# A graph-network stack: the order of work at the start of the attention heads and at the end of the last layer

### What is the reference?

```python
def _L2_gnn_ref(flow_x, graph, Wh, bh, W_out, b_out):
    def gat_layer(x, graph, W, b):
        h = x @ W
        s = jnp.einsum('bnd,bmd->bnm', h, h) * graph
        s = jnp.where(s == 0.0, NEG_INF, s)
        a = jax.nn.softmax(s, axis=2)
        return jnp.einsum('bnm,bmd->bnd', a, h) + b
    heads = jax.vmap(lambda W, b: gat_layer(flow_x, graph, W, b))(Wh, bh)
    ...
    x = jax.nn.leaky_relu(cat, negative_slope=0.01)
    out = gat_layer(x, graph, W_out, b_out)
    return jax.nn.leaky_relu(out, negative_slope=0.01)

def _L3_gnn_ref(X, A, W):
    A_td = A + jnp.eye(n, dtype=A.dtype)
    dinv = jax.lax.rsqrt(jnp.sum(A_td, axis=1))
    A_hat = dinv[:, None] * A_td * dinv[None, :]
    H = jnp.einsum('bmd,nm->bnd', X, A_hat)
    return jnp.einsum('bnd,kd->bnk', H, W)
...
h = jnp.maximum(_layernorm(x, axis=-1), 0.0)
x = x + _L2_gnn_ref(h, adj, ...)
h = jnp.maximum(_layernorm(x, axis=-1), 0.0)
x = x + _L3_gnn_ref(h, adj, L3_gnn_W)
```

### What was edited?

In the heads, the scores of step 0 are issued before the last octet is gathered, and those of step 1 right after it; the last octet's gathers use banks 2 to 5, so that banks 0 and 1 can hold the early scores. The exponentials of step 0 stand between the copies of the last octet on ScalarE. The exponentials of the first half of step 1 stand ahead of the copy of step 0's first transposes. Seven `unread` matmuls go. In the output head, the values of the third pair of tiles move to later places, the first half's sums are copied out and transposed back one tile earlier, and five `unread` matmuls go. In the last layer, the scaling of the first half's projected rows moves from VectorE (one operation) to ScalarE (four operations, one a tile), the second half's transposes and projection each stand a piece earlier among the adjacency pieces, and VectorE loads the flag before the last sum and not behind it.

```diff
+        LAST_OCT = len(SETS) * (OCTS - 1)
+        def gather_bank(u):
+            return u % 6 if u < LAST_OCT else 2 + u - LAST_OCT
...
 # TensorE, gathered(u)
                     elif u >= 6:
-                        eng.wait_ge(q_["xc_s"] if u % 2 == 0 else q_["xc_v"], (u - 6) // 2 + 1)
+                        before = u - 6 if u < LAST_OCT else u - 4
+                        eng.wait_ge(q_["xc_s"] if u % 2 == 0 else q_["xc_v"], before // 2 + 1)
...
-                for o in range(OCTS):
-                    for s in range(len(SETS)):
-                        gathered(len(SETS) * o + s)
-                    if o >= 1:
-                        for i in range(2):
-                            neighbours_turned(2 * (o - 1) + i)
...
                     if s == 0:
                         eng.wait_ge(v_["rep"], T)
-                        eng.wait_ge(q_["xc_s"], len(SETS) // 2 * OCTS - 1)
-                        eng.wait_ge(q_["xc_v"], len(SETS) // 2 * OCTS - 1)
+                        eng.wait_ge(q_["xc_s"], 4)
+                        eng.wait_ge(q_["xc_v"], 4)
+                    if s == 1:
+                        eng.wait_ge(q_["xc_s"], LAST_OCT // 2 + 1)
+                        eng.wait_ge(q_["xc_v"], LAST_OCT // 2 + 1)
...
-                scores(0)
+                for o in range(OCTS):
+                    if o == OCTS - 1:
+                        scores(0)
+                    for s in range(len(SETS)):
+                        gathered(len(SETS) * o + s)
+                    if o >= 1:
+                        for i in range(2):
+                            neighbours_turned(2 * (o - 1) + i)
+                scores(1)
                 for i in range(2):
                     neighbours_turned(2 * (OCTS - 1) + i)
                 for s in range(STEPS + 1):
-                    if s == 1:
-                        unread(3, 5)
                     if s >= 1:
                         weights_turned(s - 1, 1)
-                    if s + 1 < STEPS:
+                    if s >= 1 and s + 1 < STEPS:
                         scores(s + 1)
-                    if s == 0:
-                        unread(4, 4)
-                    elif s == STEPS - 1:
+                    if s == STEPS - 1:
...
 # ScalarE
                 for o in range(OCTS):
-                    for u in range(len(SETS) * o, len(SETS) * (o + 1), 2):
+                    for i in range(2):
+                        u = len(SETS) * o + 2 * i
+                        if o == OCTS - 1:
+                            weights(0, i)
                         eng.wait_ge(q_["gathered"], u + 1)
...
-                for s in range(STEPS + 1):
+                for s in range(1, STEPS + 1):
                     if s < STEPS:
                         weights(s, 0)
-                    if 1 <= s <= STEPS:
-                        weights_turned(s - 1, 1)
+                    if s == 1:
+                        weights_turned(0, 0)
+                    weights_turned(s - 1, 1)
...
 # VectorE
+                for o in range(OCTS):
+                    if o == 1:
+                        checked()
+                    if o == OCTS - 1:
+                        for par in range(2):
+                            top(0, par)
+                    for i in range(2):
+                        u = len(SETS) * o + 2 * i + 1
+                        eng.wait_ge(q_["gathered"], u + 1)
+                        dst, src = gathered_to(u)
+                        nc.vector.tensor_copy(dst, src).then_inc(q_["xc_v"], 1)
+                        if o == OCTS - 1 and i == 0:
+                            normalised(0, 0)
...
+                normalised(0, 1)
+                top(1, 0)
                 eng.wait_ge(q_["vt"], 2 * OCTS)
                 dst, src = turned_to(2 * OCTS - 1)
                 nc.vector.tensor_copy(dst, src).then_inc(q_["vt_v"], 1)
-                for s in range(STEPS + 2):
+                top(1, 1)
+                for s in range(1, STEPS + 2):
...
 # output head and last layer, TensorE
                         values(1, second).then_inc(h_["values"], 1)
+                    elif t == 7:
                         values(2, first)
-                    elif t == 7:
-                        values(2, second)
                         sums_back(0)
                     turned(t)
-                unread(4, 3)
+                values(2, second)
                 values(3, range(T)).then_inc(h_["values"], 1)
                 unread(2, 3)
                 sums_back(1)
-                unread(2, 3)
...
                 eng.wait_ge(h_["adj"], 16 * (T // CHUNK))
+                eng.wait_ge(c_["z3_s"], TT)
+                product(range(0, 2))
+                rows_turned(1)
+                product(range(2, 3))
+                projected(1)
+                product(range(3, 4))
                 eng.wait_ge(c_["z3"], 1)
-                product(range(0, 3))
-                rows_turned(1)
-                product(range(3, 4))
-                projected(1)
-                eng.wait_ge(c_["z3"], 2)
                 product(range(4, T)).then_inc(c_["product"], 1)
...
 # ScalarE
                     else:
+                        nc.scalar.preload_act_table(ACT.Sqrt)
+                    if t == T - 2:
                         sums_out(0)
-                        nc.scalar.preload_act_table(ACT.Sqrt)
                     turned(t)
...
+                def scaled_rows(i):
+                    if i == 0:
+                        eng.wait_ge(v_["dinv"], 1)
+                    eng.wait_ge(c_["z"], i + 1)
+                    for t in range(i * TT, (i + 1) * TT):
+                        nc.scalar.activation(z3[:, t, :], bank[(2, 7)[i]][:, t * F:(t + 1) * F], ACT.Copy,
+                                             scale=dinv[:, t:t + 1]).then_inc(c_["z3_s"], 1)
                 rooted(0)
                 sums_out(1)
                 rows_ready(0)
+                scaled_rows(0)
                 rooted(1)
                 rows_ready(1)
...
 # VectorE
                 attended(1)
-                projected(0)
                 statistics(1)
                 normalised(1)
                 projected(1)
-                eng.wait_ge(c_["z3"], 2)
+                eng.wait_ge(c_["z3"], 1)
+                eng.wait_ge(c_["z3_s"], TT)
...
                 nc.vector.tensor_copy(flags[0:1, 1:2], badrow[:, :]).then_inc(h_["flags"], 1)
+                need["vector"] = flag(eng)
                 eng.wait_ge(c_["base"], 1)
                 eng.wait_ge(c_["back"], 1)
                 nc.vector.tensor_tensor(late[4], late[3], bank[4], ALU.add).then_inc(c_["sum"], 1)
-                eng.wait_ge(c_["sum"], 1)
-                need["vector"] = flag(eng)
```

More of the change, by code:

```diff
@@ L1396, in gathered @@
                                 g0 = (q * 2 + par) * OCTS + o
-                                mm = nc.tensor.matmul(bank[u % 6][half(par), 0:8 * cap], part[:, q, :], Sel[:, g0, 0:cap, :],
+                                mm = nc.tensor.matmul(bank[gather_bank(u)][half(par), 0:8 * cap], part[:, q, :], Sel[:, g0, 0:cap, :],
                                                       start=q == q0 and j == 0, stop=q == q1 - 1 and j == 2)
@@ L1494, in gathered_to @@
                 return Xc[:, 8 * o:8 * o + 8, SET_AT[s]:SET_AT[s] + CAPS[s]].rearrange("p b c -> p c b"), \
-                    bank[u % 6][:, 0:8 * CAPS[s]].rearrange("p (c b) -> p c b", b=8)
+                    bank[gather_bank(u)][:, 0:8 * CAPS[s]].rearrange("p (c b) -> p c b", b=8)
             def turned_to(v):
@@ L1559, in weights_turned @@
                                          ACT.Copy).then_inc(q_["turned_out"], 1)
-                for s in range(STEPS + 1):
+                for o in range(OCTS):
[5 more added lines that the diff above has]
+                        dst, src = gathered_to(u)
+                        nc.scalar.activation(dst, src, ACT.Copy).then_inc(q_["xc_s"], 1)
+                    if o >= 1:
+                        eng.wait_ge(q_["vt"], 2 * o - 1)
+                        dst, src = turned_to(2 * o - 2)
+                        nc.scalar.activation(dst, src, ACT.Copy).then_inc(q_["vt_s"], 1)
+                eng.wait_ge(q_["vt"], 2 * OCTS - 1)
+                dst, src = turned_to(2 * OCTS - 2)
+                nc.scalar.activation(dst, src, ACT.Copy).then_inc(q_["vt_s"], 1)
+                for s in range(1, STEPS + 1):
                     if s < STEPS:
                         weights(s, 0)
-                    if 1 <= s <= STEPS:
-                        weights_turned(s - 1, 1)
+                    if s == 1:
+                        weights_turned(0, 0)
+                    weights_turned(s - 1, 1)
                     if s < STEPS:
@@ L1613, in checked @@
                     st.did(nc.vector.tensor_scalar(bad[:, 1:2], bad[:, 1:2], 0.0, None, ALU.is_gt))
[L1614 to L1624, removed]
                 def top(s, par):
@@ L1643, in sums_out @@
                     nc.vector.tensor_copy(dst, src).then_inc(q_["ot_v"], 1)
```

(21 more changed lines are left out.)

### What did one profiled run look like?

How to read it: one execution, slowest core, us unless ns; L and a number is a source line. 1 busy time by engine, 2 the same in 40 slices (tenths; PEclk the granted TensorE clock), 3 DMA queues, 4 the chain that set the end, 5 groups by cost and what they waited for, 6 DMA issues and landing times.

```text
span 239.5 us, 6816 instructions; the slowest of 8 cores (236.6 to 239.5 us)
## 1 busy us (share of the span) xinstructions
PE 218.2 (91%) x2510; PEld 155.7 (65%) x2511; DVE 167.9 (70%) x429; ACT 115.5 (48%) x309; POOL 33.4 (14%) x64
## 2 busy tenths in 40 slices
PE   7969999999986999999989999999899987999981
PEld 7755644677876666668588877777565534688530
DVE  1775758879754798868986576888876678746532
ACT  2431172245242953413635479999966446554100
POOL 5320315866507000000000000000000000000000
PEclk9988769999999999999999999999999999999999
DMA  6999200000000792000000000000039700000001
GB/s 133 294 334 338 107 4 3 5 0 3 3 1 0 131 172 52 0 3 1 4 3 3 3 0 3 3 3 0 3 126 276 302 1 3 0 3 0 0 4 53
DMA packets 2054, 14.24 MB, mean 59 GB/s; under 512 B 224, under 2 KB 224, under 8 KB 736
## 3 DMA queue, kind: packets, MB, share of 16 engines
q1 hardware_dynamic: 1872, 11.64, 15.1%
q0 software_dynamic: 144, 2.10, 4.9%
HBM read 15.57 MB, written 0.26 MB: 66 GB/s over the span
## 4 chain that ended last, share of the span: by engine, by line
PE 53%; DVE 7%; issue 5%; ACT 2%; DVEq 0%; ACTq 0%
PE ps L1103 9%; PE ps L1397 4%; PE ps L1744 3%; PE ps L1792 3%; PE ps L1444 3%; PE ps L283 3%; PE ps L1300 3%; PE ps L1457 3%; PE ps L1427 3%; PE ps L1781 3%; DVE picks L1933 2%; PE ps L1772 2%; PE ps L1078 2%; PE ps L1364 2%; PE ps L1348 2%
## 5 line engine op out<-in xcount | busy, mean ns | idle before, releaser
L184 PE MATMUL ps<-ones 128*128 128x128 f32 x146 | 23.2, 310 | 2.3 <-POOL ones L454 1.5
L184 PEld LDWEIGHTS ps<-ones 128*128 128x128 f32 x146 | 21.0, 222 | 3.8 <-issue 3.7
L1549 ACT ACTIVATE adjM<-ps,nmax 128x128 f32<-128x128 f32 x64 | 22.6, 377 | 0.0
L1103 PE MATMUL ps<-adjT,hn 128*64 128x256 f32 x192 | 21.8, 382 | 0.0
L1103 PEld LDWEIGHTS ps<-adjT,hn 128*64 128x64 f32 x192 | 13.3, 137 | 7.4 <-issue 1.0
L490 POOL TENSOR_TENSOR dd<-dd,beta 128x640 f32<-128x640 f32 x8 | 10.9, 1372 | 23.4 <-DVE beta L941 14.6
L1549 ACT ACTIVATION_READ_ACCUMULATOR adjM<-ps,nmax 128x1 f32 x64 | 14.0, 218 | 0.0
L1318 DVE SCALAR_TENSOR_TENSOR picks<-picks 128x512 f32<-128x512 f32 x16 | 10.3, 687 | 3.9 <-PE ps L1744 2.8
L1444 PE MATMUL ps<-ident,adjM 128*128 128x128 f32 x64 | 10.0, 280 | 3.0 <-DVE adjM L1636 3.0
L1310 ACT ACTIVATE picks<-ps,w_s 128x512 f32<-128x512 f32 x16 | 10.1, 685 | 5.4 <-PE ps L1300 4.3
L1636 DVE TENSOR_TENSOR adjM<-adjM,rz 128x512 f32<-128x512 f32 x16 | 11.1, 693 | 1.7
(11 more groups left out here) (331 smaller groups left out, 483.7 us busy)
## 6 DMA issues: line engine op xcount, KB each, us to landing
adjT<-adj_t SPq DMA_DIRECT2D x8, 1024.0 KB, 13.6
adj<-adj_n POOLq DMA_DIRECT2D x1, 2048.0 KB, 15.7
w_s<-w SPq DMA_DIRECT2D x1, 1701.0 KB, 21.8
w_s<-w SPq DMA_DIRECT2D x1, 704.5 KB, 7.6
w_s<-w SPq DMA_DIRECT2D x1, 257.0 KB, 3.8
xs<-x SPq DMA_DIRECT2D x1, 256.0 KB, 3.7
out<-adj SPq DMA_DIRECT2D x1, 256.0 KB, 3.1
```

Of the source, the lines that this page charges most:

```text
L184: nc.tensor.matmul(bank[b][:, 0:P], ones[:, :], ones[:, :], start=True, stop=True)
L1103: mm = nc.tensor.matmul(hid_in[a][half(par), :], hn[:, q, :], adjT[:, q, at:at + HALF // 2], start=False, stop=q == T - 1, skip_group_chec ...
L1549: nc.scalar.activation(Pb[:, s % 2, par, i, :], bank[2 * (s % 2) + par][:, i * COLS:(i + 1) * COLS], ACT.Exp, bias=top_g[:, s, par, i:i + ...
```

### How fast was the old version?

| | before |
|---|---|
| median of three runs | 240.5 us |
| the profiled execution's own time | 241.16 us |
| its span, slowest core | 239.5 us |
| spans of the eight cores | 236.6 to 239.5 us |
| TensorE matmul busy | 218.2 us, 91% of the span |
| VectorE busy | 167.9 us, 70% |
| ScalarE busy | 115.5 us, 48% |
| granted TensorE clock, mean of this core | 0.977 |

### Did it help?

Change in run time: -1.5%.

The changed kernel took 236.6 us, the median of four runs (236.37 to 236.86), beside 240.39 us of the kernel before (239.82 to 242.3): a ratio of 0.985, interval 0.9827 to 0.9873, or 3.8 us less.

What follows compares the result with a forecast made beforehand. It took TensorE to bound the kernel in both places. 240.5 us less 1.9 us (heads), less 2.0 us (end), plus 0.2 us (flag load) gave 236.8 us, with a range of 235.4 to 238.9 us.

Steps and rivals of the forecast that it cites:

- The heads give 1.9 us: Start of the heads: step 0's scores ahead of the last gathers save 1.9 us, which the later steps keep.
- The fillers only fill the wait for the first exponentials: Last gathers to first sums of values: unread matmul records of 1.11 and 0.83 us only fill the exponentials' round trip.
- the danger, half the clock: Last layer: without fillers TensorE gets half its clock, product's 6.45 us doubles, 243.3 us; slower by over 1%: 0.05.
- The end gives 2.0 us: product 1.3 us earlier, hole of 0.68 us closed: Output head and last layer: adjacency product starts 1.3 us earlier, 0.68 us hole before last sixteen matmuls closes; together 2.0 us.
- ScalarE's four scalings cost some 0.3 us more than VectorE's one: Last layer, first half's rows: four small ScalarE scalings cost some 0.3 us more than VectorE's one of 0.42 us.
- The first projection: Last layer: earlier copy of the first sums and dropped fillers bring it about 1.6 us forward.
- VectorE, free of that scaling, has the second half ready in time: Last layer: without the scaling and its 1.02 us wait, VectorE is in time, closing the 0.68 us hole.
- The flag load ahead of the sum costs 0.2 us: Kernel's end: loading the flag before the last sum may put 0.2 us on the path.

Runs made afterwards that it cites:

- the end's part alone: Kernel before with only the edits behind the heads' loops (output head, ScalarE's scaling, product's pieces, flag load ahead of the last sum): 238.12 us, ratio 0.9878.

### Why was the prediction right?

The main cause, outright: work of TensorE that waited for nothing was put where TensorE had waited for other engines. In the heads, step 0's scores ahead of the last gathers let the first exponentials run under them, and the work from the first gather to the output head takes 66.7 instead of 68.55 us on all eight cores. In the output head, sixteen matmuls of values stand where a filler had waited for copies, and in the last layer TensorE no longer waits 0.68 us for VectorE ahead of the product's last matmuls: from the output head's first scores over its last transpose to the scaling of the adjacency product it takes 24.8 and 15.6 instead of 26.2 and 16.35 us. With the heads' part of the change alone the heads' stretch was 66.7 us and the two behind it as before; with the end's part alone the heads' stretch was as before and the two behind it were those of the whole change. The unread matmuls were not the cost: dropped with nothing reordered they gave no time back (240.98 us beside 240.65 us). The kernel went from 240.39 to 236.6 us, forecast 236.8.

Point by point:

- *The heads give 1.9 us.* Measured 1.8 us in the trace. 2.3 us were gained by the first sums of values; TensorE then waited for VectorE's scaling, and that for ScalarE's exponentials (waits of TensorE of 0.46 and 0.72 us), which gave 0.4 us back by the second sums. From there on the steps kept the rest, as forecast. In time the heads' part alone gave 0.8 us.
- *The fillers only fill the wait for the first exponentials.* Right about the time: dropping all thirteen fillers of both parts with nothing reordered took 240.98 us beside 240.65 us, and the heads became no faster on any core (at the end 0.45 us came back). But they did have a use. The forecast named the danger, half the clock, and looked for it in the wrong place, the last layer, where the clock stayed at 1.00: without the heads' seven, after idle pieces of 1.22 and 0.85 us, TensorE's granted clock was 0.54 for 3.7 us on core 1, at its lower level of 1.2 GHz nearly throughout, and six of eight cores lost 1.0 us. The Trainium skill, "TensorE: Matmul & The Clock Gate", Part 1 ("What's actually happening"), says that the gate sets the clock by how busy the engine has recently been; this trace agrees in that the clock was 1.00 on all eight cores with the fillers and fell on six when idle pieces took their place; on the two others it stayed at 1.00 over the same pieces. The early scores close those idle pieces with real work, and the clock stayed at 1.00 in that part on all eight cores. So the reordering is what made it safe to leave the fillers out.
- *The end gives 2.0 us: product 1.3 us earlier, hole of 0.68 us closed.* Measured 2.1 us. The start of the product came 1.33 us earlier, relative to the output head's first scores, and from there to the product's scaling it took 0.78 us less, as the hole closed.
- *ScalarE's four scalings cost some 0.3 us more than VectorE's one.* Too small: they took 0.93 us where VectorE's took 0.42 us, 0.5 us more. The first projection in turn came 1.8 us earlier, not 1.6; that the product's start fits the forecast is luck, as the two misses cancelled. The Trainium skill, "VectorE: DVE Perf Modes", "The TRN2 errata", gives a fixed cost for each operation, for ScalarE reading PSUM 172 cycles beside one for each element; four operations of 64 elements at 1.2 GHz come to 0.79 us by it, an estimate. The trace agrees in the spacing, as the four start 0.20 to 0.21 us apart (0.20 us by that figure), but each lasts 0.31 to 0.32 us, so the last one ends after 0.93 us.
- *VectorE, free of that scaling, has the second half ready in time.* Shown by giving the scaling back to VectorE: TensorE waited 0.86 us ahead of the second transposes, the stretch from the last transpose to the product's scaling was 16.25 instead of 15.6 us, and the kernel took 238.2 us. The slower engine was the better one, since VectorE's chain decided when the second half was ready.
- *The flag load ahead of the sum costs 0.2 us.* It delays the last sum by 0.26 us, near the forecast, but the kernel with the load put back behind the sum took 237.0 us, no less: there the stretch behind the sum was 5.0 instead of 4.45 us. In two other kernels with the load behind the sum that stretch was 4.6 and 4.5 us, so the 5.0 us can't be put down to the load. That the load's cost reaches the time was not shown; the step took the sum's start for the end.

What stays open: the heads' part alone gained 0.8 us of time (interval 0.2 to 1.5) where its stages gained 1.8 us. 0.5 us of the difference stood behind the last sum in the profiled execution, where the output's store landed after 4.7 to 4.8 us on three cores and after 2.9 to 3.5 us on the others, beside two larger fetches of instructions begun after its issue on the three and one on the others; about 0.4 us was a wider spread of the slowest core above the mean, whose cause no run isolated. In the whole change neither shows: the mean of the spans went down by 3.9 us and the time by 3.8 us. Within the end's part, the order of the product's pieces, the earlier copy of the sums and the moved values were not run one by one; their shares are read from the traces.

### What carries over to other kernels?

Where an engine waits for a round trip through two others, look for work ahead of the wait that the round trip doesn't need, and start the trip before that work. A filler matmul in a wait costs little (of thirteen here, 0.45 us lay on the path) and can hold the clock: don't count it as gain when it goes, and look at the clock of every core when it is dropped without real work in its place. Here that cost 1.0 us on six cores in one place and nothing in another. Give an operation to the engine whose chain doesn't decide, even when it takes twice as long there, and measure changes of a few tenths by stretches between fixed instructions on every core, since the slowest core's total scatters by more: a part whose stretches gained 1.8 us showed 0.8 us of time.

### What did the runs show of the hardware that was not expected?

- Six of eight cores of one execution dropped their clock over the same idle pieces and two did not (clock from 131 to 147 us 0.89 and 1.00). One core's trace doesn't show this.
- The same 256 KB store at the end landed 2.6 to 4.8 us after its issue, by core and kernel. Fetches of instructions stood beside it every time. The six slowest of 64 stores (4.1 to 4.8 us) are those in which two of the larger fetches began after its issue or less than 0.1 us ahead of it; beside a single one it landed after 2.6 to 3.5 us. That the fetches delay it is not shown.
- VectorE's load of one flag into a register held back its next operation by 0.26 us, although the flag had been written 0.23 us before the transposes that the operation waits for had ended.
